# Two attention layers over a sparse graph on one core: layer 1's lists, mean and root placed anew

### What does this kernel compute?

```python
h = jnp.maximum(_layernorm(x, axis=-1), 0.0)         # x: 8192 x 64
x = x + _L0_gnn_ref(h, adj, L0_gnn_W, L0_gnn_a)      # adj: 8192 x 8192 int32, sparse
h = jnp.maximum(_layernorm(x, axis=-1), 0.0)
x = x + _L1_gnn_ref(h, adj, L1_gnn_W, L1_gnn_a)
# each layer (layer 0 uses W.T):
Wh = h @ W
e = jax.nn.leaky_relu((Wh @ a1)[:, None] + (Wh @ a2)[None, :], negative_slope=0.2)
attention = jax.nn.softmax(jnp.where(adj > 0, e, NEG_INF), axis=1)
out = jax.nn.elu(attention @ Wh)
```

### Which lines change?

It gives each unit and each tail its own step numbers for weighing, summing, scaling, finishing, turning and copying. Layer 1's first two lists are made at steps 65 and 66, the third where all three were. The mean of the first 15 quads is summed by TensorE at step 73, of the last quad at the end; before, it was 10 quads at step 67 and 6 at the end. The rectifying is done by ScalarE where it copies the turned features out of PSUM, and the root is multiplied onto the rows by VectorE where they leave PSUM, in place of a pass ahead of the turning and a plain copy on ScalarE. Unit 13 keeps 12 slots in place of 16. A job's chunks are at least two, in the last job four. The copies of layer 1's turned dense pieces go from VectorE to ScalarE. In the diff, hunk headers and empty lines are left out.

```diff
...
     slots: int
     rounds: int
     scored: int
-    lag: int
+    weighed: int
+    summed: int
+    scaled: int
     @property
     def last(self):
...
     def picks(self):
         return 8 * self.rounds
-    @property
-    def weighed(self):
-        return self.scored + self.lag
-    def summed(self, at, every):
+    def chunk_summed(self, at, every):
         half, part = divmod(at, every // 2) if self.n > G4 else (0, at)
-        return self.weighed + self.lag - 1 + half, 1 + 2 * part
+        return self.summed + half, 1 + 2 * part
 @dataclass(frozen=True)
...
     half: int
     scaled: int
     finished: int
-    grown: int
     turned: int
-UNITS = (Unit(1, 3, 30, 2, 11, 3), Unit(4, 4, 26, 2, 15, 3), Unit(8, 4, 22, 2, 18, 3), Unit(12, 4, 24, 2, 21, 3),
-         Unit(16, 4, 20, 2, 25, 3), Unit(20, 4, 20, 2, 29, 3), Unit(24, 4, 18, 1, 32, 2), Unit(28, 4, 16, 1, 36, 2),
-         Unit(32, 8, 24, 1, 44, 2), Unit(40, 8, 22, 1, 52, 2), Unit(48, 4, 18, 1, 55, 2), Unit(52, 4, 16, 1, 59, 2),
-         Unit(56, 4, 16, 1, 63, 2), Unit(60, 4, 16, 1, 67, 2))
+    copied: int
+UNITS = (Unit(1, 3, 30, 2, 11, 14, 16, 16), Unit(4, 4, 26, 2, 15, 18, 20, 20), Unit(8, 4, 22, 2, 18, 21, 23, 23),
+         Unit(12, 4, 24, 2, 21, 24, 26, 26), Unit(16, 4, 20, 2, 25, 28, 30, 30), Unit(20, 4, 20, 2, 29, 32, 34, 34),
+         Unit(24, 4, 18, 1, 32, 35, 37, 37), Unit(28, 4, 16, 1, 37, 39, 40, 40), Unit(32, 8, 24, 1, 44, 46, 47, 48),
+         Unit(40, 8, 22, 1, 52, 54, 55, 56), Unit(48, 4, 18, 1, 55, 57, 58, 58), Unit(52, 4, 16, 1, 59, 61, 62, 62),
+         Unit(56, 4, 16, 1, 63, 65, 66, 66), Unit(60, 4, 12, 1, 67, 68, 69, 70))
 KEPT = [sum(u.slots for u in UNITS[:k]) for k in range(len(UNITS) + 1)]
 STEPS = 80
...
 JOINED = DENSE_AT[-1] + 6
-GROWN = {1: 27, 2: 30, 3: 33, 4: 37, 5: 40, 6: 42, 7: 45, 0: 50, 8: 53, 9: 61, 10: 63, 11: 67, 12: 70, 13: 74}
-TAILS = []
-for u, grown in GROWN.items():
-    unit = UNITS[u]
-    if u == 0:
-        TAILS.append(Tail(0, 0, 0, JOINED + 3, JOINED + 5, grown, grown + 1))
-    else:
-        at = unit.weighed + unit.lag - 2 + unit.n // G4
-        TAILS += [Tail(unit.first // G4 + h, u, h, at, at + unit.lag + h, grown + h, grown + h + unit.lag - 1)
-                  for h in range(unit.n // G4)]
-POWERS = tuple(GROWN)
+STAGES = ((1, 0, 23, 25, 28), (2, 0, 26, 28, 31), (3, 0, 29, 31, 34), (4, 0, 33, 35, 38), (5, 0, 37, 39, 41), (6, 0, 40, 42, 44),
+          (7, 0, 42, 45, 47), (0, 0, 48, 49, 51), (8, 0, 50, 51, 53), (8, 1, 51, 54, 56), (9, 0, 58, 59, 61), (9, 1, 59, 61, 63),
+          (10, 0, 60, 63, 65), (11, 0, 64, 65, 67), (12, 0, 70, 71, 73), (13, 0, 72, 73, 75))
+TAILS = [Tail(UNITS[u].first // G4 + h, u, h, UNITS[u].scaled if u else JOINED + 3, finished, turned, copied)
+         for u, h, finished, turned, copied in STAGES]
+POWERS = (1, 2, 3, 4, 5, 6, 7, 0, 8, 9, 10, 11, 12, 13)
 POW_AFTER = {4: (1,), 5: (2,), 6: (3,), 7: (4, 5, 6), 8: (7, 0), 9: (8,), 11: (9,), 12: (10,), 13: (11, 12, 13)}
 ALWAYS_0 = (16, 14, 12, 12, 10, 10, 10, 8, 12, 12, 6, 6, 6, 6)
...
     job, out = JOBS[j], []
     for h, n in halves(job.n):
         most = CHUNK // (n * F)
-        count = -(-job.slots // most)
+        count = max(4 if j == len(JOBS) - 1 else 2, -(-job.slots // most))
         size = -(-job.slots // count)
         out += [(h, n, s, min(s + size, job.slots)) for s in range(0, job.slots, size)]
     return out
...
         hT_ready = sem("hT_ready")
         wh_done = sem("wh_done")
         wh_copied = sem("wh_copied")
+        rows_ready = sem("rows_ready")
         scores_turned = sem("scores_turned")
         mean_summed = sem("mean_summed")
         mean_ready = sem("mean_ready")
...
                 t0 = TAILS[i].quad * G4
                 row = t0 // 16 * SPAN + t0 % 16 * P
-                sp.wait_ge(wh_copied, QUADS + i + 1)
+                sp.wait_ge(rows_ready, i + 1)
                 sp.dma_start(tabs[1][row:row + G4 * P, :].rearrange("(t p) c -> p t c", p=P),
                              by_tile(wh[:, cols(t0, ROW, G4)], G4)).then_inc(table_stored, 16)
...
                     if (t, part) == (DENSE_AT[k] - 2, 3):
                         load_dense_0(k)
                 for n, tail in enumerate(TAILS):
-                    if (t, part) == (tail.turned + 2, 3):
+                    if (t, part) == (tail.copied + 2, 1):
                         store_rows(n)
             for n, tail in enumerate(TAILS):
-                if (tail.turned + 2) * PARTS + 3 - PARTS >= STREAM - RING:
+                if (tail.copied + 2) * PARTS + 1 - PARTS >= STREAM - RING:
                     store_rows(n)
             store_mean(1)
...
             def power_of(n):
                 u = POWERS[n]
                 t0, tiles = (0, G4) if u == 0 else (UNITS[u].first, UNITS[u].n)
-                pool.wait_ge(spread_ready, n + 1)
+                pool.wait_ge(spread_ready, 1 + max(i for i, tail in enumerate(TAILS) if tail.unit == u))
                 pool.tensor_tensor(rstd[:, t0:t0 + tiles], var[:, t0:t0 + tiles], power[:, 0:tiles], ALU.pow).then_inc(powered, 1)
             pool.wait_ge(gaps_stored, 16 * 2 * PARTS)
...
                 act.wait_ge(h_turned, g + 1)
                 if g >= 2:
                     act.wait_ge(wh_done, g - 1)
-                act.activation(hT[g % 2][:, :], (psD if g < QUADS and g % 2 else psH)[:, 0:2 * P], ACT.Copy).then_inc(hT_ready, 1)
-            def copy_rows(g, t0):
+                act.activation(hT[g % 2][:, :], (psD if g < QUADS and g % 2 else psH)[:, 0:2 * P],
+                               ACT.Copy if g < QUADS else ACT.Relu).then_inc(hT_ready, 1)
+            def copy_rows(g):
                 act.wait_ge(wh_done, g + 1)
-                act.activation(wh[:, cols(t0, ROW, G4)], (psS[1] if g < QUADS and g % 2 else psW)[:, 0:G4 * ROW], ACT.Copy)\
+                act.activation(wh[:, cols(g * G4, ROW, G4)], (psS[1] if g % 2 else psW)[:, 0:G4 * ROW], ACT.Copy)\
                     .then_inc(wh_copied, 1)
             def exp(j):
...
                 act.wait_ge(dense_scored, at + 1)
                 act.activation(dense_rows(at), dense_rows(at), ACT.Exp, bias=dense_neg[:, k:k + 1],
                                accum_out=dense_sums[:, k:k + 1]).then_inc(dense_exped, 1)
+            def copy_pieces(at):
+                act.wait_ge(p_turned, at + 1)
+                act.wait_ge(dense_block, at)
+                act.activation(pT[0][:, :], psD[:, :], ACT.Copy)
+                act.activation(pT[1][:, :], psH[:, :], ACT.Copy).then_inc(pT_ready, 1)
             def dense_scales(l):
                 act.wait_ge(dense_spread, l + 1)
...
                     for i, tail in enumerate(TAILS):
                         if tail.turned == t - 1:
                             copy_turned(QUADS + i)
-                if part == 2:
-                    for i, tail in enumerate(TAILS):
-                        if tail.turned == t - 2:
-                            copy_rows(QUADS + i, tail.quad * G4)
             act.wait_ge(set_up, 1)
             square(0)
...
                 for g in GROUPS_AT.get(n, ()):
                     copy_turned(g)
                     if g:
-                        copy_rows(g - 1, (g - 1) * G4)
+                        copy_rows(g - 1)
                 if n == TABLED:
-                    copy_rows(QUADS - 1, (QUADS - 1) * G4)
+                    copy_rows(QUADS - 1)
                 if t <= LAST:
                     sign(t, part)
                 if n < 2:
...
                 if k >= 1:
                     for i, h, n, t0 in tails_of(j - 1):
                         elu_exp(i, n)
+                if 1 <= k <= PIECES:
+                    copy_pieces(PIECES + k - 1)
                 if k < PIECES:
                     dense_exp(PIECES + k)
             dense_scales(1)
...
             def turn_features(g):
-                pe.wait_ge(h_ready, g + 1)
+                if g < QUADS:
+                    pe.wait_ge(h_ready, g + 1)
+                    turned_from = hst[g % 2]
+                else:
+                    pe.wait_ge(spread_ready, g - QUADS + 1)
+                    turned_from = hp[(g - QUADS) % 4]
                 if g >= 2:
                     pe.wait_ge(hT_ready, g - 1 if g < QUADS else g)
                 for k in range(G4 // 2):
                     done = pe.transpose((psD if g < QUADS and g % 2 else psH)[:, k * P:(k + 1) * P],
-                                        hst[g % 2][:, k * 2 * F:(k + 1) * 2 * F], ident[:, :])
+                                        turned_from[:, k * 2 * F:(k + 1) * 2 * F], ident[:, :])
                 done.then_inc(h_turned, 1)
             def multiply(g, l):
                 pe.wait_ge(hT_ready, g + 1)
                 if g >= 2:
-                    pe.wait_ge(wh_copied, g - 1 if g < QUADS else g)
+                    pe.wait_ge(wh_copied, min(g - 1, QUADS))
+                if g > QUADS:
+                    pe.wait_ge(rows_ready, g - QUADS)
                 for k in range(G4 // 2):
```

(52 more changed lines are left out.)

### What does the profiler show before the change?

One profiled execution on the slowest core, in us unless ns is written; L12 is line 12 of the kernel. 1 busy time (PEld: TensorE's weight loads), 2 busy tenths in 40 slices (PEclk: granted clock), 3 DMA queues, 4 the chain that ended last, 5 costly groups with the idle time before them and its releaser, 6 DMA issues.

```text
span 1142.8 us, 13092 instructions
## 1 busy us (share of the span) xinstructions
PE 775.3 (68%) x3660; PEld 538.5 (47%) x3660; DVE 658.2 (58%) x1897; ACT 563.9 (49%) x422; POOL 554.8 (49%) x503
## 2 busy tenths in 40 slices
PE   3666665867796777866785787765054966777684
PEld 2422223635563455533462464543043855566583
DVE  7341553868776463642465356554376677877855
ACT  5667677867867777878748769600000000000100
POOL 9107646165364330051016423550777777767770
PEclk9995656879897889776798699877567988898797
DMA  9999999999999999999969999610811101111110
GB/s 324 303 235 406 401 402 402 416 401 410 414 402 410 411 406 418 414 403 406 419 259 378 400 406 397 272 17 14 310 19 15 24 16 25 22 23 24 20 22 10
DMA packets 89616, 299.32 MB, mean 262 GB/s; under 512 B 48138, under 2 KB 50342, under 8 KB 57284
## 3 DMA queue, kind: packets, MB, share of 16 engines
q1 hardware_dynamic: 74532, 289.65, 66.1%
q0 software_dynamic: 14368, 8.74, 4.0%
q10 hardware_dynamic: 640, 0.07, 0.1%
HBM read 298.35 MB, written 6.51 MB: 267 GB/s over the span
## 4 chain that ended last, share of the span: by engine, by line
DMA 40%; PE 19%; DVE 10%; issue 10%; ACT 9%; POOL 8%; DVEq 2%; POOLq 1%; SPq 1%; ACTq 0%
DMA arena<-in_adj 40%; PE psS L800 13%; ACT arena L562 8%; POOL G L500 8%; PE psC L744 4%; DVE arena L1086 3%; PE psA L771 1%; PE psW L764 1%; SPq L382 1%; DVE arena L1161 0%; DVE arena L1159 0%; POOLq L519 0%; DVEq L1116 0%; DMA G<-table,idx 0%; DVE code L956 0%
## 5 line engine op out<-in xcount | busy, mean ns | idle before, releaser
L500 POOL DMA_INDIRECT G<-table,idx x449 | 505.2, 1125 | 388.6 <-issue 266.3
L562 ACT ACTIVATE arena<-arena,minus_half 128x2048 bf16<-128x2048 int32 x252 | 501.1, 1999 | 155.5 <-DMA arena<-in_adj 145.1
L744 PE MATMUL psC<-arena,planes 128*128 128x342 bf16 x1512 | 331.3, 374 | 163.0 <-ACT arena L562 158.1
L800 PE MATMUL psS<-arena,ident 128*128 128x256 f32 (+1 forms) x1448 | 347.2, 403 | 70.6 <-DVE arena L1086 70.6
L800 PEld LDWEIGHTS psS<-arena,ident 128*128 128x128 f32 x1448 | 293.3, 207 | 120.9 <-issue 67.6
L744 PEld LDWEIGHTS psC<-arena,planes 128*128 128x128 bf16 x1512 | 158.8, 113 | 319.4 <-ACT arena L562 172.5
L1086 DVE TENSOR_TENSOR arena<-G,e 128x704 f32<-128x704 f32 (+6 forms) x260 | 210.3, 879 | 37.8 <-PE psS L800 37.8
L956 DVE MAX8 code<-psC 128x8 f32<-128x342 f32 x63 | 32.9, 522 | 260.5 <-PE psC L744 260.5
L580 ACT ACTIVATE e<-e 128x64 f32<-128x64 f32 (+11 forms) x24 | 7.0, 293 | 241.2 <-DVE e L1071 241.2
L528 POOL TENSOR_TENSOR rstd<-var,power 128x4 f32<-128x4 f32 (+1 forms) x14 | 17.3, 1233 | 171.3 <-DVE var L1135 142.5
L790 PE MATMUL psA<-ident,length 128*1 128x128 f32 x48 | 12.4, 354 | 100.0 <-DVE idx L994 67.7
(11 more groups left out here) (151 smaller groups left out, 584.9 us busy)
## 6 DMA issues: line engine op xcount, KB each, us to landing
arena<-in_adj SPq DMA_DIRECT2D x252, 1024.0 KB, 13.9
G<-table,idx POOLq DMA_INDIRECT x449, 3.2
acc<-in_adj SPq DMA_DIRECT2D x8, 512.0 KB, 14.9
acc<-scores SPq DMA_DIRECT2D x8, 512.0 KB, 16.0
arena<-in_adj SPq DMA_DIRECT2D x8, 512.0 KB, 11.3
arena<-scores SPq DMA_DIRECT2D x8, 512.0 KB, 12.2
table<-wh SPq DMA_DIRECT2D x4, 528.0 KB
table<-wh SPq DMA_DIRECT2D x16, 132.0 KB
```

Of the source, the lines that this page charges most:

```text
L500: pool.indirect_dma_start(out=G[b][:, k * ROW:(k + 1) * ROW], out_offset=None, in_=tabs[JOBS[j].layer], in_offset=bass.IndirectOffsetOnAxi ...
L562: act.activation(signs[n % SIGNS][:, 0:PART], ring[n % RING].bitcast(I32), ACT.Sign, bias=minus_half[:, :])\
L744: done = pe.matmul(psC[c][:, 0:WIDTH], planes[part * PER_PART + k], signs[n % SIGNS][:, k * WIDTH:(k + 1) * WIDTH], start=(part == 0 and k ...
L800: done = pe.matmul(psS[h][:, 0:n * F], ident[:, :], prod[nth % 2][:, (k - lo) * n * F:(k - lo + 1) * n * F], start=(k == 0), stop=(k == jo ...
```

### How fast was the old version?

| | before |
|---|---|
| median of 3 runs | 1147.46 us |
| the profiled execution | 1144.67 us |
| its span | 1142.8 us |
| PE, DVE, ACT, POOL busy | 775.3, 658.2, 563.9, 554.8 us |
| granted TensorE clock, mean | 0.808 |
| last search of the stream (tile 63) starts | 739.76 us |
| first gather of layer 1 starts | 802.26 us |

### What was predicted before the run?

The prediction took layer 0's last list to set the order where the change acts, the stream before it bound by DMA. Terms 1.7 - 1.2 - 1.7 = -1.2 us gave 1146 us, between 1139 and 1152.

### What happened to the run time?

New time over old: 1.0066, so slower.

The changed kernel takes 1153.12 us (median of 9 runs, 1149.62 to 1154.12); the kernel before, timed beside it, 1144.64 us (9 runs, 1141.52 to 1149.20). The ratio is 1.0066, with a 95% interval of 1.0045 to 1.0087: about 7.6 us slower (the two medians alone differ by 8.5 us; this text goes by the ratio and its interval). The profiled execution of the changed kernel took 1149.62 us and has a span of 1147.8 us, 5.0 us more than before; it is the shortest of the nine, so the trace shows less than the whole loss.

A forecast was written before the change was run, and what follows sets the result against it.

The forecast's parts named there:

- the copies taken off VectorE: In layer 1, copies of turned pieces go to ScalarE; they stand on the chain in one job, claimed gain 1.2 us.
- the earlier start of the last job: In layer 1's last job, TensorE starts after 6 slots, not 12: claimed gain 1.7 us, its 12.2 us of sums unchanged.
- The means: Between unit 13's finish and its features' turning, TensorE adds 15 quads, 30 matmuls: 9 or 8.6 us, net +4.
- The way to slower that the forecast named: TensorE's clock stays low through the means, 13 us, and the lists cost their full time: ends near 1152 us.
- Two lists of layer 1 ahead of unit 13's score: At layer 0's end, the score slips about 4.4 us, yet unit 13's sums finish about 1 us earlier.
- The first gather starts 1.3 us sooner after the mean: At layer 1's start, the list no longer stands between mean and first gather: -1.3 us.
- The matrix stream is hardly touched: Before layer 0's last list, the stream is bound by DMA and hardly touched; no size given.

### Why was the prediction wrong?

The forecast was 1146 us, no measurable change, with 1139 to 1152 as its range. Measured were 1153.12 us and a ratio of 1.0066 (1.0045 to 1.0087). The steps that failed are the two gains of the sum behind the change-over from layer 0 to layer 1: 1.2 us for the copies taken off VectorE and 1.7 us for the earlier start of the last job. They came out as 1.8 us lost in layer 1 and 1.2 us lost at the end.

**The main cause** of the loss, its largest single part, is where the mean of layer 1 is summed. TensorE sums 15 quads, 30 matmuls, between the finish of unit 13 and the turning of its features: 9.34 us, in which the turning waits from 787.7 to 797.5. With 28 of those matmuls put right behind unit 13's sums alone, the kernel took 1146.48 us, ratio 1.0000 (0.9985 to 1.0015), and the mean came 55.9 us after the last search of the stream (tile 63) in place of 62.3. Nothing else of the change was touched in that run. In the kernel before, the same late sums moved the mean by only 0.6 us (1147.11 us, ratio 1.0018, 1.0003 to 1.0033): there they started 1.6 us ahead of the variance at the high clock and took 6.83 us, part of them ran while the root was made, and behind the last tail 2 matmuls (0.61 us) took the place of 12 (3.67 us). By the Trainium skill, "PSUM — Partial Sum Buffer", section "Engine vs sequencer instructions", matmuls start and complete in program order; the trace agrees, as the two transposes were ready 9.8 us before they ran.

Point by point:

- *The means: 8.6 to 9 us on the path, net +4 with what leaves it.* Right, if a little small. They took 9.34 us, and from the variance of the last tail to the finished mean it was 13.8 us against 9.25, +4.55. The way to slower that the forecast named, the clock low through all the means (13 us), did not occur: it was low for the first 13 of the 30.
- *Two lists of layer 1 ahead of unit 13's score make it 4.4 us late, but the finish of unit 12 goes under TensorE's sums, and 24 matmuls replace 32, so the sums end 1 us earlier.* Right in the outcome. The score came 4.1 us later counted from the last search (32.7 against 28.6), the reciprocal behind the sums 0.8 us earlier (44.2 against 45.0). The sizes within are off and cancel, which is luck: two lists of 5 and 2.5 us less 3.75 us of idle time make 3.75 us, not 4.4; the weighing began 1.1 us later, not 1.8; and the 24 matmuls took 7.54 us against 8.84, 1.3 us less and not 2.2.
- *The first gather starts 1.3 us sooner after the mean, for its list is made.* The mechanism was right, the term too large. From the reduction to the gather 3.33 us are left of 3.97: the gather then waits for the store of the scores. With this, the way from the last search to the first gather grew by 3.1 us, where the forecast had 1.7.
- *The copies of the turned dense pieces leave the chain in one job, -1.2 us.* This step failed. The score of the job behind did come earlier (40.6 us after the one ahead, not 42.1), but VectorE then waits longer for TensorE's sums ahead of its reciprocals, 22.7 us in place of 14.3 up to the last score. Layer 1 took 290.0 us between its first and its last score, not 288.2. A row on the chain of waits was taken as removable, without the wait right behind it. And the last score waits for its gather, with VectorE idle for 10.7 us before and 12.0 after: from 1012.19 us (before) and 1015.84 us (changed) on, GpSimd issues gathers all but without a pause, 105.5 and 105.7 us to that score. What released it there is the end of a weighing, and the copies had stood behind that weighing, not ahead of it.
- *The last job starts TensorE 1.7 us sooner and so ends 1.7 us sooner.* This step failed, and by its sign: 2.9 us of error in the sum. TensorE did start 1.6 us sooner. But there are two buffers for products: with four chunks VectorE waits for TensorE in the midst of weighing, and 5.2 us of put-off work, which had lain under the sums, ended at 1141.4, 2.1 us after TensorE. The stage from the last score to the end took 26.3 us, not 25.1; with two chunks put back it took 25.1 again, and the whole 1151.73 us (ratio 1.0039, 1.0022 to 1.0056). The forecast looked at the chain that ended last, on which that work does not appear, and not at what else VectorE had to do before the end.
- *The matrix stream is hardly touched.* Open. The last search started at 739.8 and 738.9 us in two traces with the old order of the tails, at 738.8 to 744.1 in six with the new (the middle is 742.4). Two or three microseconds lost there would make up the rest between the 5.0 us of the traces and the 7.6 us of the ratio, but one trace each of so scattered an event does not show it.

The terms that the forecast took as gains behind the change-over (-2.9 us) came out as +3.0 in the traces (+1.8 in layer 1, +1.2 at the end), of which the end is explained. Of layer 1's 1.8 us the cause is not settled, but it is narrowed down. Nearly all of it, 1.7 us, lies ahead of the point from which GpSimd runs without a pause. The copies do not make it: from the first gather to that point it is 210.6 us in two kernels that differ only in the engine of the copies. It is 211.2 to 211.5 us in the four kernels with the lists early and 209.9 to 210.6 in the four with the lists late; why, no run shows. TensorE's clock plays into it too: the 104 matmuls of the third job took 24.4 us before and 25.7 after, 25.4 to 25.7 in the three kernels with the means late and 24.2 to 24.6 in the five others.

By the traces, the lists made early cost rather than save. Unit 13's gather had landed 25.4 us after the last search, sooner than before (28.7), and VectorE, busy with the second list, came to the score at 32.7; the mean can only follow. In the code the lengths of the lists are turned into the same PSUM bank in which the mean is summed, and the means wait until both lists are counted. By the Trainium skill, "PSUM — Partial Sum Buffer", section "The four PSUM rules", a matmul that starts a sum clears the written marks of its whole bank, in the groups of 32 partitions that it writes, so a sum of means could not stay open across the turning of a length; no run here shows what would happen. With the lists behind the mean, and ten of the quads summed while unit 13's gather still ran, the mean came 52.3 us after the last search against 55.6 with early lists. The kernel took 1141.79 us, ratio 0.9969 (0.9951 to 0.9987), against 0.9988 (0.9973 to 1.0003) with early lists, two intervals that overlap; with the copies of layer 1's dense pieces also back on VectorE it took 1140.62 us, ratio 0.9937 (0.9916 to 0.9959). The remainder of the change (the root on rows leaving PSUM, the rectifying on ScalarE, 12 slots, the finish of unit 12 under the sums) is a gain as a whole; its parts were not run one by one.

### What carries over to other kernels?

When a wait of one engine is filled with work that must be done "sometime", ask what stands behind that work in the same engine's program: 30 matmuls that nobody needed yet held two transposes that everybody waited for. Place such work where the engine is idle and its next instruction is not ready, here right behind the unit's sums. And before chunks are made smaller for an earlier start, look at what the producer does after its last chunk: with two buffers it becomes tied to the consumer, and work that was free comes out at the end.

### What did the runs show of the hardware?

The same 30 matmuls with one column of weights took 6.83 us at a granted clock of 1.00 (with the means late in the kernel before) and 9.34 us in the changed kernel, where the engine had been idle for 2.66 us before them and started at 0.50, that is at 1.2 and not at 2.4 GHz. At the low level their weight loads came 0.44 us apart, and 17 loads at the end, nearly all at the high level, took 3.65 us, 0.21 us each. By the Trainium skill, "TensorE: Matmul & The Clock Gate", section "What's actually happening", an idle array runs at 1.2 GHz; the trace agrees (0.50 behind the 2.66 us of idle time). Where the engine had been idle for only 0.57 us before them, it stayed at 1.00.

How long the clock stays low after a start differed from trace to trace where the code at that place was the same: the 48 matmuls of the last job, fed in two chunks, took 12.16 to 12.22 us in five traces and 13.26 us in a sixth where the clock rose later. Fed in four chunks they took 12.95 and 13.00 us. A stage with one such start is not known to better than about 1 us from one trace.
